# Handing lane attention's last row to the gated stage, and moving the stores of hidden units to ScalarE

### Which function is being tuned?

```python
x = x + tanh(g_xattn[0]) * window_attention(layernorm(x), ctx)
x = x + tanh(g_ffn[0])   * quantized_ffn(layernorm(x))
x = x + tanh(g_xattn[1]) * lane_attention(layernorm(x), ctx, ctx)
x = x + tanh(g_ffn[1])   * swiglu(layernorm(x))
# swiglu: D = 1024, hidden 2752, low-rank terms of rank 16 on gate, up and down
gate = x @ gate_w.T + (x @ gate_a.T) @ gate_b.T
up   = x @ up_w.T   + (x @ up_a.T)   @ up_b.T
h    = silu(gate) * up
out  = h @ down_w.T + (h @ down_a.T) @ down_b.T
```

### Which lines change?

1. The last batch's statistics, its normalised row, its four differences and its stores are taken out of lane attention and done inside unit 0 of the gated stage.
2. Tiles that the gated stage needs first (raw weights of unit 0, the tiles of x3n numbered 0 to 3, the low-rank factors) get places outside lane attention's own memory, and are zeroed and loaded while lane attention works on its last batch. In the gated stage three of these places later serve other tiles.
3. Unit 1 has a second pair of raw tiles, loaded at the start of the stage; its merging is moved ahead in unit 0, and the tiles are turned into other PSUM banks.
4. Stores of hidden units are issued by ScalarE instead of SyncE.
5. Eight pieces for the down product, not four, are loaded ahead of it, and this before the last down weights are handled.

```diff
 def lane_attention(...)   # SyncE
                 if b == B - 2:
                     sp.wait_ge(S["xb"], b + 1)
                     sp.dma_start(x[:, :], x_in[b + 1]).then_inc(S["xl"], 16)
+                    sp.wait_ge(S["t"], NK * (B - 1))
+                    next_loads(sp)
                 store_norm(b - 1, (b - 1) // 2, (b - 1) % 2)
-                sp.wait_ge(S["res"], b + 1)
-                sp.dma_start(x_out[b], y[:, :]).then_inc(S["out"], 16)
                 if b == B - 2:
+                    sp.wait_ge(S["res"], b + 1)
+                    sp.dma_start(x_out[b], y[:, :]).then_inc(S["out"], 16)
                     store_sums(b // 2 - 2)
+                    next_factors(sp)
             store_sums(B // 2 - 2)
-            store_norm(B - 1, B // 2 - 1, 1)
-            store_sums(B // 2 - 1)
-            sp.wait_ge(S["out"], 16 * B)
-            sp.wait_ge(S["ynout"], 16 * B)
-            sp.wait_ge(S["trout"], 8 * B)
+            sp.wait_ge(S["out"], 16 * (B - 1))
+            sp.wait_ge(S["ynout"], 16 * (B - 1))
+            sp.wait_ge(S["trout"], 8 * (B - 2))
...
+        def next_loads(sp):
+            for m, n in enumerate(("gate", "up")):
+                sp.dma_start(gated["raw"][m]..., a[f"L1_ffn_{n}_w"]...[:, :, 0:P]).then_inc(G[f"w{m}"], 16)
+            for t in range(4):
+                ...
+                sp.dma_start(to[:, 512 * (t % 2):512 * (t % 2) + 512], x3n[t, :, 0, :]).then_inc(G[f"r{t}"], 16)
...
 def swiglu_ffn(...)   # SyncE
-            load_row(0)
-            load_raw(0)
+            load_row(4)
+            load_raw(1)
             sp.dma_start(g[:, 0:1], everywhere(gates[1:2], P)).then_inc(S["consts"], 16)
-            sp.wait_ge(S["zero"], 3)
-            sp.dma_start(la[0:R3, :].bitcast(F32), gate_a).then_inc(S["consts"], 16)
-            sp.dma_start(la[UP:UP + R3, :].bitcast(F32), up_a).then_inc(S["consts"], 16)
-            load_factors(0)
-            for n in range(1, 5):
-                load_row(n)
+            sp.dma_start(x_out[B - 1], last["y"]).then_inc(G["out"], 16)
             load_factors(1)
             for n in range(5, 9):
                 load_row(n)
             store_merged(0)
-            for n in range(9, 17):
+            for n in range(9, 13):
                 load_row(n)
-            load_raw(1)
-            for n in range(17, 28):
+            sp.wait_ge(G["yn"], 1)
+            sp.dma_start(rows_in[B // 2 - 1, :, 2, :], last["yn1"][:, 512:D]).then_inc(G["out"], 16)
+            load_raw(2)
+            for n in range(13, 17):
                 load_row(n)
+            sp.wait_ge(G["tr"], 4)
+            sp.dma_start(rows_in[B // 2 - 1, :, 3:7, :], last["tr"]).then_inc(G["out"], 16)
             load_factors(2)
+            for n in range(17, 22):
+                load_row(n)
+            store_merged(1)
+            for n in range(22, 28):
+                load_row(n)
...
-                store_hidden(u - 1, 0)
-                store_hidden(u - 1, 1)
...
+                else:
+                    sp.wait_ge(S["m"], products(u) + 1)
+                    for p in range(RING):
+                        load_piece(0, p, h0)
+                    sp.wait_ge(S["wl"], quarters(NU - 1))
+                    for p in range(RING, 2 * RING):
+                        load_piece(0, p, h1)
             store_down(LAST - 1)
...
 # ScalarE
             silu_even(0)
-            high_x(20, 21, 22, 23)
-            high_x(24, 25, 26, 27)
-            high_hidden(0, 0)
+            act.wait_ge(G["out"], 48)
             high(1, 0, 0, 0, 1)
             high_sum(1, 1, 1)
+            high_x(20, 21, 22, 23)
...
                     silu_even(u)
+                    store_hidden(u - 1, 0)
+                    store_hidden(u - 1, 1)
...
 # TensorE
             for u in range(NU):
...
-                    if u < LAST and k == (5 if u == 0 else 0):
+                    if u < LAST and k == (2 if u == 0 else 0):
                         merge(u + 1, 0)
-                    if u < LAST and k == (6 if u == 0 else 3):
+                    if u < LAST and k == 3:
                         merge(u + 1, 1)
...
             for p in range(NP):
-                down_piece(0, p, h0 if p < RING else h)
+                down_piece(0, p, h0 if p < RING else h1 if p < 2 * RING else h)
```

More of the change, by code:

```diff
@@ L511, in ffn_tiles @@
     s = Scope(nc, ctx, "fe")
-    tiles = {"wt0": s.sb("wt0", [P, NK, NK, P], BF16), "rows": s.sb("rows", [P, 2, D])}
+    tiles = {"at": -(-nc.sbuf_base // 32) * 32, "wt0": s.sb("wt0", [P, NK, NK, P], BF16), "rows": s.sb("rows", [P, 2, D])}
     return tiles, {n: s.sem(n) for n in ("wt0", "rows")}
@@ L517, in lane_tiles @@
     s = Scope(nc, ctx, "early")
+    x_at = -(-nc.sbuf_base // 32) * 32
     rows = s.sb("x", [P, 4, D])
-    tiles = {"x": rows, "g": s.sb("g", [P, 2]), "wo": [rows[:, k, :] for k in range(4)],
+    tiles = {"at": x_at, "x": rows, "g": s.sb("g", [P, 2]), "wo": [rows[:, k, :] for k in range(4)],
              "q": ffn["rows"][:, 0, :].rearrange("p (k t) -> p k t", t=P),
@@ L1436, in lane_attention @@
         x, xb, y, yn0 = early["wo"]
[L1437 to L1442, removed]
+        yn = [yn0, last["yn1"]]
+        tr, st, mv, half, rstd = (last[n] for n in ("tr", "st", "mv", "half", "rstd"))
         gbo = s.sb("gbo", [P, D])
@@ L1896, in _, with gated_tiles, at, swiglu_ffn @@
             project(B - 1, (LAST + 1) % 2)
-def swiglu_ffn(nc, x_in, rows_in, gates, gate_wt, up_wt, down_wt, gate_a, up_a, gate_b, up_b, down_a, down_b, out):
+def gated_tiles(nc, ctx, ffn, early):
+    s = Scope(nc, ctx, "h")
+    late_at = -(-nc.sbuf_base // 32) * 32
+    late = s.sb("late", [P, 4, D])
+    def at(name, offset, shape):
+        return nc.alloc_sbuf_tensor_at(f"h_{name}", shape, F32R, offset=offset)
+    ffn_at, x_at = ffn["at"], early["at"]
+    wide = ffn["wt0"][:, :, :, :].rearrange("p o k t -> p (o k t)").bitcast(F32)
+    last = {"yn0": early["wo"][3], "yn1": late[:, 0, :], "y": early["wo"][2],
+            "tr": late[:, 1:3, :].rearrange("p a (b n) -> p (a b) n", n=512),
+            "st": s.sb("st", [P, 2, 6]), "mv": s.sb("mv", [P, 2]), "half": s.sb("half", [P, 1]), "rstd": s.sb("rstd", [P, 1])}
+    tiles = {"raw": [wide[:, 0:D], wide[:, D:2 * D], ffn["rows"][:, 1, :]],
+             "la": at("la", ffn_at + 8 * D, [P, D]), "lb": at("lb", ffn_at + 12 * D, [P, D]),
+             "sl": [at(f"sl{i}", ffn_at + 16 * D + 1536 * i, [P, 3, P]) for i in range(2)],
+             "wdl": at("wdl", ffn_at + 16 * D, [P, D]), "ab": at("ab", ffn_at + 8 * D, [P, 2, D]),
+             "t4": at("t4", late_at, [P, 2, NK // 2, 512]), "b22": at("b22", x_at, [P, 2, NK // 2, 512]),
+             "late": [at(f"late{i}", late_at + 8 * D * i, [P, 2, D]) for i in range(2)],
+             "x": [at(f"x{i}", x_at + 8 * D * i, [P, 2, D]) for i in range(2)]}
+    names = "zero ab sld w0 w1 w2 r0 r1 r2 r3 r4 stats aggr rstd yn tr out".split()
+    return last, tiles, {n: s.sem(n) for n in names}
+def swiglu_ffn(nc, x_in, rows_in, gates, gate_wt, up_wt, down_wt, gate_a, up_a, gate_b, up_b, down_a, down_b, out, last, tiles, G, x_out):
     HID = gate_wt.shape[1]
@@ L1925, in swiglu_ffn, with down_tile @@
         base = -(-nc.sbuf_base // 32) * 32
-        ctx.enter_context(nc.sbuf_tensor("g_arena", [P, LAST * SLOT + D], F32R))
+        ctx.enter_context(nc.sbuf_tensor("g_arena", [P, 16 * SLOT], F32R))
         def at(name, slot, shape, dt=F32R):
             return nc.alloc_sbuf_tensor_at(f"g_{name}", shape, dt, offset=base + int(4 * SLOT * slot))
[L1931 to L1942, removed]
+        SPREAD = {T2: 0, T3: 2, B11: 4, T1: 6, B21: 8}
+        LOANED = {T4: tiles["t4"], B22: tiles["b22"]}
+        xs = [at(f"xs{j}", SPREAD[j], [P, 2, KH, 512]) if j in SPREAD else LOANED[j] for j in range(7)]
+        wq = [at(f"wq{i}", 10 + 0.5 * i, [P, 2, 512]) for i in range(NQ)]
+        sums = [at(f"s{i}", 15 + 0.25 * i, [P, 512], F32) for i in range(4)]
+        h0 = at("h0", 14, [P, RING, 2, 256])
+        h1 = at("h1", 15, [P, RING, 2, 256])
+        la, lb, sl, wdl = (tiles[n] for n in ("la", "lb", "sl", "wdl"))
+        raw = tiles["raw"]
+        SLOTS = (0, 1, 2, 3, "late", "late", 4, 5, 6, 7, 8, 9, "x", "x", 10, 11, 12, 13, 14, "ab", 15)
+        def down_tile(f):
+            if SLOTS[f] == "ab":
+                return tiles["ab"]
+            if SLOTS[f] in ("late", "x"):
+                return tiles[SLOTS[f]][f % 2]
+            return at(f"wd{f}", SLOTS[f], [P, 2, D])
+        wd = [down_tile(f) for f in range(LAST)]
         ta = s.sb("ta", [P, 2, 512])
@@ L1945, in swiglu_ffn @@
         hf = s.sb("hf", [P, 2, 512])
+        h_at = -(-nc.sbuf_base // 32) * 32
         h = s.sb("h", [P, RING, 2, 256], F32R)
+        second = [nc.alloc_sbuf_tensor_at(f"g_second{m}", [P, D], F32, offset=h_at + 4 * D * m)[:, :] for m in range(2)]
         xr = s.sb("xr", [P, 512])
@@ L1950, in swiglu_ffn @@
         m1, u2, u3, c22 = ta[:, 0, :], ta[:, 1, :], tc[:, 0, :], tc[:, 1, :]
```

(94 more changed lines are left out.)

126 lines of the change are left out of this document (65 added, 61 removed).

### Where does the old version spend its time?

The page is one execution under the profiler, slowest core; times in us unless marked ns, Lnnn a source line. Parts: engine busy times, 40 slices in busy tenths (PEclk is TensorE's granted clock), DMA queues, the critical chain, the costliest instruction groups (busy, mean ns, idle before and its releaser), DMA issues. The chain is left out here.

```text
span 3348.8 us, 51985 instructions
## 1 busy us (share of the span) xinstructions
PE 3110.1 (93%) x20493; PEld 2370.7 (71%) x20493; DVE 1852.1 (55%) x2538; ACT 1054.2 (31%) x1555; POOL 705.2 (21%) x589
## 2 busy tenths in 40 slices
PE   7999979988599989999999489999899999899999
PEld 6788846655277776666666378887788887778877
DVE  3111138877788838778777368887666665210000
ACT  2222233322233326455545133333333333200000
POOL 0000020000000013333333235555255443000000
PEclk9999989999799989999999799999999999999999
DMA  5334356775522131222222444444544545642443
GB/s 186 117 113 142 116 146 141 153 169 106 207 73 76 64 135 67 83 98 96 85 88 85 143 150 164 154 162 144 169 152 153 174 167 174 219 162 95 147 144 103
DMA packets 370423, 445.61 MB, mean 133 GB/s; under 512 B 157488, under 2 KB 264624, under 8 KB 367296
## 3 DMA queue, kind: packets, MB, share of 16 engines
q1 hardware_dynamic: 366784, 440.18, 41.1%
q10 hardware_dynamic: 3456, 2.90, 0.3%
HBM read 257.69 MB, written 176.79 MB: 130 GB/s over the span
## 5 line engine op out<-in xcount | busy, mean ns | idle before, releaser
L2676 PE MATMUL g_ps<-g_xs,g_wq 128*128 128x512 f32 x3648 | 859.9, 393 | 2.0 <-POOL g_wq L2242 2.0
L2676 PEld LDWEIGHTS g_ps<-g_xs,g_wq 128*128 128x128 f32 x3648 | 683.4, 189 | 140.0 <-issue 2.7
L2758 PE MATMUL g_ps<-g_wd,g_h 128*128 128x512 f32 x2016 | 461.9, 391 | 13.7 <-DMA g_h<-g_hidden 12.6
L2758 PEld LDWEIGHTS g_ps<-g_wd,g_h 128*128 128x128 f32 x2016 | 380.2, 189 | 95.0 <-DMA g_h<-g_hidden 13.5
L2242 POOL TENSOR_TENSOR g_wq<-g_s,g_wq 128x512 fp32r<-128x512 f32 x168 | 242.0, 1451 | 216.9 <-ACT g_wq L2292 216.9
L2242 POOL TENSOR_TENSOR g_wq<-g_raw,g_wq 128x512 fp32r<-128x512 f32 x130 | 185.4, 1426 | 279.9 <-ACT g_wq L2288 279.9
L2618 DVE TENSOR_TENSOR g_ta<-g_ps,g_ta 128x1024 f32<-128x1024 f32 x4 | 4.9, 1224 | 370.7 <-PE g_ps L2755 370.7
L1368 PE MATMUL kv_gps<-kv_xh,kv_wh 128*128 128x512 f32 x512 | 205.5, 401 | 1.0 <-DVE kv_xl L1265 1.0
L1368 PE MATMUL kv_gps<-kv_xh,kv_wl 128*128 128x512 f32 x512 | 200.7, 392 | 0.0
L1368 PE MATMUL kv_gps<-kv_xl,kv_wh 128*128 128x512 f32 x512 | 200.7, 392 | 0.0
L1668 ACT COPY a_pt<-a_tps 128x1024 f32<-128x1024 f32 x128 | 129.4, 1011 | 205.3 <-PE a_tps L1826 205.0
(11 more groups left out here) (277 smaller groups left out, 5016.1 us busy)
## 6 DMA issues: line engine op xcount, KB each, us to landing
g_h<-g_hidden SPq DMA_DIRECT2D x176, 256.0 KB, 2.7
g_hidden<-g_h SPq DMA_DIRECT2D x84, 512.0 KB, 6.3
g_merged<-g_raw SPq DMA_DIRECT2D x43, 512.0 KB, 3.6
g_raw<-g_merged SPq DMA_DIRECT2D x43, 512.0 KB, 4.1
kv<-kv_y SPq DMA_DIRECT2D x16, 1024.0 KB, 5.7
early_x<-x SPq DMA_DIRECT2D x32, 512.0 KB, 6.0
g_down<-g_raw SPq DMA_DIRECT2D x22, 512.0 KB, 7.7
g_raw<-g_down SPq DMA_DIRECT2D x22, 512.0 KB, 4.2
```

The costliest lines, as they stand in the source:

```text
L2676: w = pe.matmul(ps[:, bank(u, to), :], wq[q % NQ][:, l, P * k:P * k + P], xs[j][:, r, k, :], start=(first and k == 0 and a == 0), stop=(la ...
L2758: w = pe.matmul(to, tile[:, p % RING, l, cols], wd[f][:, r, os], start=(f == 0 and a == 0), stop=False)
```

### What were the times without the change?

| | |
|---|---|
| time, median of 3 | 3353.57 us |
| time of the profiled execution | 3350.69 us |
| its span | 3348.8 us |
| PE busy | 3110.1 us, 93% |
| DVE, ACT, POOL busy | 1852.1, 1054.2, 705.2 us |
| first instruction of the gated stage on PE | 1887.57 us |
| first of its seven-product matmuls | 1899.6 us |
| first matmul of the down product | 2841.1 us |

### What did the forecast say?

The prediction took TensorE, busy for 93% of the span, to bound the kernel; 24 + 8 + 8 + 2 = 42 us off 3353.6 gave about 3312 us, with a range of 3298 to 3328 us.

### Faster or slower?

The kernel now needs 1.0% less time.

The changed kernel took 3319.97 us (median of 4 runs, 3314.45 to 3323.26) against 3353.99 us for the kernel before: a ratio of 0.9899, with a 95% interval of 0.9882 to 0.9916. In a second group of runs it was 3319.05 against 3348.77 us, 0.9914 (0.9901 to 0.9928). So it is 30 to 34 us faster, inside the predicted range, and short of the 42 us of the sum.

What follows compares the result with a forecast made beforehand.

Steps and rivals of the forecast that it cites:

- the largest term: From lane attention's last result to the gated stage: TensorE's 28.34 us idle shrinks, 24 us less.
- The term for units 0 and 1: Gated stage, units 0 and 1: second pair of raw tiles removes waits of 7.8 and 6.2 us; 8 of 14 gained.
- The handover: Lane attention to gated stage: last row no longer holds the block's end, first tiles are there; 24 us less.
- The 2 us by the clock: After the long idle time, clock 0.50 for 12 us; a shorter gap gives back some 2 us.
- The start of the down product: The 10.2 us wait for hidden pieces falls away with pieces 4 to 7 loaded ahead; 8 us gained.
- The stores on ScalarE: Steady units: stores moved to ScalarE bring nothing by themselves, since no wait of TensorE stands on them.
- The rival: Unit 0: new in-order waits starve tile turning, three stops of some 17 us; about 3360 us; slower has chance 0.04.

### Why was the prediction right, and where its sum was too large?

The forecast was 3312 us, 42 us faster; the kernel took 3319.97 us, 34 us faster by the medians and 29.8 us by the part that the change touches (from lane attention's last result to the end: 1490.0 us before and 1460.2 us after, means of two profiles each). The mechanism of the largest term was right. The term for units 0 and 1 was too large, the stores were taken at nothing and brought some 4.5 us (one profile), and about 11 us of slower matmuls were not in the sum at all. That the result lies in the range owes something to errors of both signs.

**The handover: right, and the main cause.** The step said that nothing of the last row would hold the block's end, that all first tiles would be there, and that this gains 24 us and 2 us more by the clock. TensorE's idle time fell from 28.34 to 2.95 us, and from the last result to the first seven-product matmul it took 13.4 us in place of 40.3 to 40.7: 27.1 us, nine tenths of the whole gain. It has two serial parts. With the last row finished in lane attention again this stretch was 15.7 us longer, with the loads put back into the gated stage 11.7 us. The 2 us by the clock came about as well: between TensorE's first instruction of the stage and the first seven-product matmul its matmuls were busy for 5.00 us in place of 7.00, at a granted clock of 0.75 in place of 0.50, and the stretch took 10.6 us in place of 12.0.

**Units 0 and 1: this step was too large.** The step took 8 us of 14 us of waits as gained. Up to the last matmul of unit 1 the gain was 2.3 us. The 7.8 us stop on a tile of x3n was removed as said, and so was the wait of 6.2 us for the weight additions of unit 1. But stops of 9.4 and 3.8 us took their place at tiles 13 and 22, because SyncE issues in order and had the third raw load and the store of unit 1's merged weights ahead of those tiles. The forecast had named these waits but had not walked the queue tile by tile against the turning, which takes one tile every 1.2 us with five buffers. With the tiles issued ahead of the waits units 0 and 1 took 67.1 us in place of 76.7, and all seven-product units 12.1 us less: the 8 us were there to be had, and the order of the queue gave them away.

**Left out of the sum: matmuls that start later, one after the other.** Between unit 1 and the last seven-product matmul the changed kernel lost 5.8 us, although TensorE waited less there (15.5 us in place of 18.5, counted from 100 us after the first seven-product matmul). Two of the seven tiles that the matmuls stream (`h_t`, `h_b`), and five of the tiles of down weights (`h_late`, `h_x`, `h_ab`), now lie in the places that were made outside the gated stage's own memory block. The same 84 matmuls, one unit's worth, the kernel before first, then the changed one (start, duration, and the number of matmuls that began back to back):

```profile
2601.91 19.20 PE L2676 MATMUL g_ps<-g_xs,g_wq 128*128 128x512 f32 x84
2620.95 0.62 PE L2662 MATMUL g_ps<-g_lb,g_sl 128*128 128x512 f32 x2
```

```profile
2569.84 2.93 PE L2753 MATMUL g_ps<-g_xs,g_wq 128*128 128x512 f32 x12
2572.61 2.98 PE L2753 MATMUL g_ps<-h_t,g_wq 128*128 128x512 f32 x12
2575.42 2.92 PE L2753 MATMUL g_ps<-h_b,g_wq 128*128 128x512 f32 x12
2578.18 11.07 PE L2753 MATMUL g_ps<-g_xs,g_wq 128*128 128x512 f32 x48
2589.09 0.62 PE L2739 MATMUL g_ps<-h_lb,h_sl 128*128 128x512 f32 x2
```

From their first start to that of the next instruction they take 19.04 us before and 19.25 us after, with no wait in it. Twelve matmuls on `h_t` take 2.81 us and twelve on `h_b` 2.76 us, where 12 of the 84 before took 2.72 us; the first twelve, on a tile whose name stayed but whose place in the block is another one, take 2.77 us. Over the whole stage, at full clock, matmuls on `h_t` start 235 ns apart and on `h_b` 230 ns, and the matmuls at the same positions of the kernel before 227 ns; on `h_late`, `h_x` and `h_ab` it is 234, 229 and 230 ns, against 227. The mean over all seven-product matmuls rose from 227.1 to 229.4 ns in every one of the eleven profiles of the changed kernel and its edits. An estimate from these means (pairs less than 300 ns apart) is 8.5 us over 3648 seven-product matmuls and 2.6 us over 2016 down matmuls, 11 us in all. No run put the tiles back, so that the places cause it is inferred from which matmuls are slower. The tiles of weights (`g_wq`) moved too, and which of the moves counts, and why, stays open.

**The start of the down product: right.** The step expected 8 us from four more hidden pieces loaded ahead. The first group of the down product took 8.7 us less (mean of two profiles each; 10.7 us by the first of them). With only four pieces ahead it took 7 to 9 us more than in the changed kernel, and the stop on hidden pieces came back with 8.8 us. Groups 2 to 4, whose instructions are the same but for the places of tiles, then lost 4.2 us and the end 1.3 us, which no term had foreseen.

**The stores on ScalarE "bring nothing by themselves": wrong.** The step looked only for waits in the steady units. With the stores back on SyncE the gated part was 5.5 to 6.9 us longer, 2.9 us of it a stop ahead of the first down matmul, where the kernel before lost some 3 us too: the reload of the first down weights stood behind stores that waited for the hidden values of the last-but-one unit. In the steady units the step was nearly right (1.5 us in 940). The Trainium skill, "DMA: Bandwidth & Descriptors", section "Issuing engines are not separate DMA queues", says that initiating DMAs on several engines only saves the sequencer's time to initiate them. Here that time, about 0.5 us a store, was not what counted: all the seven-product units together gained 1.5 us, and the 2.9 us came from SyncE's queue, which must wait in order and holds up what stands behind; a second issuing engine takes that wait away. The measurement decides.

**The loss in groups 2 to 4: not foreseen, and only half explained.** The slower matmuls are 0.7 us a group: without a dip of the clock a group took 121.1 us before and 121.8 us or more after. The rest is dips: the granted clock fell near group ends. Two stretches of the changed kernel at the end of its second group, and the same place of the kernel before:

```profile
3054.00:3058.00 4.00, 4.00 (x9) 1.83 (x9) 2.26 (x3) 0.00 (x0) 0.00 (x0) 0.71 0.20 66
3058.00:3062.00 4.00, 4.00 (x11) 3.13 (x10) 1.85 (x2) 0.00 (x0) 0.00 (x0) 0.50 0.83 314
```

```profile
3096.00:3100.00 4.00, 4.00 (x11) 1.70 (x10) 2.36 (x2) 0.00 (x0) 0.00 (x0) 1.00 0.22 66
3100.00:3104.00 4.00, 4.00 (x19) 3.30 (x19) 2.36 (x2) 0.00 (x0) 0.00 (x0) 1.00 0.66 243
```

PE shows no idle time in any of the four. At the lower clock (0.50, which is 1.2 of 2.4 GHz) 11 matmuls began in 4 us, at the higher one 19. TensorE waits for nothing in these groups in either kernel. Of the 4.2 us some 2 us are thus the slower matmuls and 2 us the dips; why the changed kernel has more of them (4 of 33 groups took under 122 us, against 4 of 6 in the kernel before) stays open.

**What would have made it slower.** The rival said that SyncE's new waits would starve the turning and cost three stops of some 17 us. The starving came, with 13.2 us in two stops, which is less than half of what the handover gave.

### What carries over to other kernels?

At the seam between two stages, list what the last instruction of the one and the first of the other wait for: here 27 of 30 us were a last row's tail and first loads that had nothing to do with each other, and 3.8 us of it were paid back where the row's work was put. Then write down the issue order of the queue that feeds the new stage beside the pace of its consumer, and put nothing with a wait of its own ahead of a transfer that is needed sooner; that order alone was worth 12 us. Where a change moves tiles to other places, compare the start-to-start time of the same matmuls before and after: 2.3 ns each, with no wait to be seen, came to more than 8 us. Judge such a change by the stretch it touches, since the stages ahead of it moved by up to 10 us between executions of the same instructions.

### What did the runs show of the hardware?

At the end of each down group matmuls of 128 and of 64 rows alternate. Timeline of the changed kernel at the end of its second group:

```profile
3052.43 0.50 PE L2833 MATMUL g_ps<-h_wdl,g_h 128*128 128x512 f32 x1
3052.86 0.50 PE L2834 MATMUL g_ps<-h_wdl,g_h 64*128 64x512 f32 x1
3053.29 0.49 PE L2833 MATMUL g_ps<-h_wdl,g_h 128*128 128x512 f32 x1
```

They start 0.43 us apart at a granted clock of 1.00, where matmuls of 128 rows alone start 0.23 us apart (4.49 us for 19 of them just before). The Trainium skill, "TensorEngine Tiling (Array Packing)", section "Key Properties", says that changing the tiling mode drains TensorE. The rows agree with that if matmuls of 64 and of 128 rows are two such modes, and no run here tried it apart. The 16 of them take some 6.7 us at full clock (3093.27 to 3099.97 us in the kernel before), four times per kernel, and the dip shown above (0.71 from 3054 us) began among the last of them.
